# First sublayer of a two-layer decoder kernel: quantised experts in chunks of four tiles, with rows fetched by index

**Profile.** The page is one execution under the profiler, slowest core; times in us unless marked ns, Lnnn a source line. Parts: engine busy times, 40 slices in busy tenths (PEclk is TensorE's granted clock), DMA queues, the critical chain, the costliest instruction groups (busy, mean ns, idle before and its releaser), DMA issues. The chain is left out here.

```text
span 2735.6 us, 53162 instructions
## 1 busy us (share of the span) xinstructions
PE 2262.3 (83%) x16090; PEld 1884.1 (69%) x16090; DVE 1937.0 (71%) x5241; ACT 1677.2 (61%) x5944; POOL 875.2 (32%) x1072
## 2 busy tenths in 40 slices
PE   2221299999969999999569994899999899999966
PEld 1010289999847777777349994688888789999844
DVE  3876578888857777777587773899999735555544
ACT  3222288888846666666327773788888745555521
POOL 0433334434322222222235552555554201111010
PEclk9555699999989999999769997999999989999988
DMA  5101300000000000000337783111111010000000
GB/s 211 48 19 50 122 5 4 6 6 4 4 1 1 0 0 0 0 0 0 113 121 252 250 251 113 17 19 19 17 19 15 0 39 6 6 6 6 2 0 31
DMA packets 64760, 122.00 MB, mean 45 GB/s; under 512 B 11085, under 2 KB 51312, under 8 KB 62520
## 3 DMA queue, kind: packets, MB, share of 16 engines
q0 software_dynamic: 23568, 63.85, 8.7%
q1 hardware_dynamic: 41128, 57.40, 6.1%
HBM read 99.65 MB, written 24.18 MB: 45 GB/s over the span
## 5 line engine op out<-in xcount | busy, mean ns | idle before, releaser
L903 ACT ACTIVATE p<-bank,nm 128x128 f32<-128x128 f32 x896 | 319.5, 387 | 73.3 <-DVE nm L1076 73.3
L1227 POOL TENSOR_TENSOR work<-work 128x512 f32<-128x512 f32 x128 | 162.4, 1268 | 519.0 <-DVE work L1056 519.0
L146 PE MATMUL bank<-weights_b_r,qko_r 128*128 128x256 f32 x1792 | 287.3, 289 | 0.0
L146 PEld LDWEIGHTS bank<-weights_b_r,qko_r 128*128 128x128 f32 x1792 | 241.0, 191 | 15.9 <-issue 15.3
L146 PE MATMUL bank<-weights_a_r,qko_r 128*128 128x256 f32 x1280 | 235.2, 307 | 1.4 <-DVE qko_r L1070 1.4
L146 PE MATMUL bank<-weights_a_r,xT_hi 128*128 128x512 f32 (+1 forms) x512 | 204.0, 398 | 9.3 <-DVE xT_lo L1004 4.0
L1076 DVE TENSOR_REDUCE nm<-bank 128x4 f32<-128x512 f32 x256 | 164.9, 686 | 62.7 <-PE bank L760 62.7
L903 ACT ACTIVATION_READ_ACCUMULATOR p<-bank,nm 128x1 f32 x896 | 203.7, 227 | 0.0
L146 PE MATMUL bank<-weights_b_r,xT_hi 128*128 128x256 f32 (+1 forms) x640 | 191.7, 337 | 2.2 <-ACT qko L892 2.2
L146 PEld LDWEIGHTS bank<-weights_a_r,qko_r 128*128 128x128 f32 x1280 | 179.8, 191 | 17.4 <-issue 15.3
L760 PEld LDWEIGHTS bank<-qko 64*128 64x128 f32 x2048 | 125.1, 188 | 53.7 <-issue 53.0
(11 more groups left out here) (447 smaller groups left out, 6711.6 us busy)
## 6 DMA issues: line engine op xcount, KB each, us to landing
moe_out<-work SPq DMA_DIRECT2D x47, 256.0 KB, 2.7
weights_b<-l0a_wg_in SPq DMA_DIRECT2D x1, 2304.0 KB, 10.6
X<-x_in SPq DMA_DIRECT2D x1, 2048.0 KB, 17.7
weights_a<-l0x_wq_in SPq DMA_DIRECT2D x1, 2048.0 KB, 12.0
weights_a<-l0x_wo_in SPq DMA_DIRECT2D x2, 1024.0 KB, 18.8
weights_b<-l0f_wq_in SPq DMA_DIRECT2D x1, 2048.0 KB, 7.8
weights_a<-l0f_wo_in SPq DMA_DIRECT2D x1, 2048.0 KB, 14.0
moe_rows<-X SPq DMA_DIRECT2D x4, 512.0 KB, 3.0
```

The lines of the kernel that those rows point to most:

```text
L146: mm = nc.tensor.matmul(out, x, y, start=(first and n == 0), stop=(last and n == len(ops) - 1), **kw)
L903: e = nc.scalar.activation(p_buf(h, a)[:, b, :], PSs[a][:, b * P:(b + 1) * P], ACT.Exp, bias=B.nm[:, j:j + 1], accum_out=B.sums[:, h, j:j ...
L1227: nc.gpsimd.tensor_tensor(B.qr[:, :], B.t1[:, :], B.t2[:, :], ALU.add).then_inc(q_roped.sem, 1)
```

**Old kernel.**

| | before |
|---|---|
| median of 3 runs | 2736.93 us (2736.61 to 2737.83) |
| the profiled execution | 2737.35 us, span 2735.6 us |
| mean granted TensorE clock | 0.909 |
| TensorE busy | 83% |
| VectorE busy | 71% |
| ScalarE busy | 61% |
| GpSimd busy | 32% |

**Computes.**

```python
def _act_quant(x):
    s = 127.0 / jnp.clip(jnp.max(jnp.abs(x), axis=-1, keepdims=True), 1e-05)
    return jnp.clip(jnp.round(x * s), -128.0, 127.0) / s
def _weight_quant(w):
    s = 1.0 / jnp.clip(jnp.mean(jnp.abs(w)), 1e-05)
    return jnp.clip(jnp.round(w * s), -1.0, 1.0) / s
def _bitlinear(x, w, nw):
    xn = _rmsnorm(x, nw, BIT_EPS)
    return _ste(_act_quant(xn), xn) @ _ste(_weight_quant(w), w)
def _mlp(x, wg, wd, ng, nd):
    y = _bitlinear(x, wg, ng)              # 256 -> 2 x 128
    g, u = jnp.split(y, 2, axis=-1)
    return _bitlinear(jax.nn.silu(g) * u, wd, nd)   # 128 -> 256
```

**Patch.**

- The 16 shared tiles and the 1536 slots (12 tiles of 128 slots, each with rows of one expert or of two in halves) become seven chunks of four tiles, all in one block with the gate and the routing. Statistics of a chunk are four columns of one instruction.
- The shared rows are weighed, scaled and rounded while the gate is made.
- Instead of scattering rows into a zeroed buffer, the kernel inverts the slots: 32 products of one-hot matrices add up the token number of each slot, and a second 32 its gate. Twelve indirect DMAs fetch the rows of x by these token numbers.
- ScalarE writes the bf16 copies (subtracting the rounding constant) and scales the expert outputs by the gate of their slot. Row norms of the shared tiles use the squares that the gate needs anyway.
- The shared output is added to X in place. The 32 gathers at the end add the expert rows to X in the DMA; VectorE then only takes the statistics of the layer norm.

The removed lines are those of the listing above (`bit_units`, the scatters, the combination). The core of what is added:

```diff
+CH = 4
+SHARED, CHUNKS = T // CH, (T + SLOT_TILES) // CH
+SS, MS, RS, AM, MAG, INV, A, DQ = range(8)
...
+def tile_experts():
+
+    return [sorted({(s * P) // CAP_BIT, (s * P + P - 1) // CAP_BIT}) for s in range(SLOT_TILES)]
...
+    v.xw = part(at, SHARED * CH * D)
+    v.xin = part(at + SHARED * CH * D, SLOT_TILES * D)
...
+    v.ng = tiles(B.qko[:, 0:(SLOT_TILES + 1) * D], D)
+    v.nd = tiles(B.v[:, :, :].rearrange("p a n -> p (a n)")[:, 0:SLOT_TILES * F_BIT], F_BIT)
+    v.nd_shared = B.t1k
+    ring = lambda t, n: t.bitcast(BF16).rearrange("p (b n) -> p b n", b=n)
+    v.xq = ring(B.work[:, :], 4)
+    v.xqT = ring(B.p[:, 1, :, :].rearrange("p a n -> p (a n)"), 2)
+    v.hid = B.pT
+    v.hq = ring(B.ctx4[:, :], 2)
+    v.hqT = ring(B.qko[:, 3328:3840], 2)
...
+            nc.vector.tensor_scalar(v.stat[:, MS, 0:T], B.ssall[:, :], 1.0 / D, 1e-8, ALU.mult, ALU.add).then_inc(chip.zeros.sem, 1)
...
+            nc.gpsimd.tensor_tensor(v.stat[:, RS, 0:T], v.stat[:, MS, 0:T], chip.mhalf[:, 0:T], ALU.pow)
...
+    def x_rows(c):
+
+        return v.xw[:, c * CH * D:(c + 1) * CH * D] if c < SHARED else (
+            v.xin[:, (c - SHARED) * CH * D:(c - SHARED + 1) * CH * D])
...
+    def halves(c, j):
+
+        if c < SHARED:
+            return [(0, P, NW - 1)]
+        e = experts[(c - SHARED) * CH + j]
+        return [(0, P, e[0])] if len(e) == 1 else [(0, P // 2, e[0]), (P // 2, P, e[1])]
...
+            for c in range(SHARED, CHUNKS):
+                sp.wait_ge(*written(c + 1))
+                at = (c - SHARED) * CH
+                sp.dma_start(dram["outputs"][at * P:(at + CH) * P, :].rearrange("(t p) d -> p t d", p=P),
+                             v.out[:, at:at + CH, :]).then_inc(stored.sem, 16)
+            sp.wait_ge(*stored(16 * (CHUNKS - SHARED)))
...
+            def to_bf16(c):
+                act.wait_ge(*quant(c + 1))
+                if c >= 4:
+                    act.wait_ge(*turned(c - 3))
+                nc.scalar.activation(v.xq[:, c % 4, :], x_rows(c), ACT.Copy, bias=-ROUND).then_inc(quantb.sem, 1)
...
+            def row_squares(s):
+                if s % CH == 0:
+                    act.wait_ge(*rows_in[s // CH](16 * CH))
+                if s >= 2:
+                    act.wait_ge(*ss(s - 1))
+                nc.scalar.activation((B.junk, B.res)[s % 2][:, 0:D], v.xin[:, s * D:(s + 1) * D], ACT.Square,
+                                     accum_out=v.stat[:, SS, T + s:T + s + 1]).then_inc(ss.sem, 1)
...
+            def scale_out(c):
+                act.wait_ge(*down(c + 1))
+                act.wait_ge(*gates_made(c + 1))
+                for j in range(CH):
+                    s = (c - SHARED) * CH + j
+                    a = nc.scalar.activation(v.out[:, s, :], down_bank(j), ACT.Copy, scale=out_coef[:, s:s + 1])
+                a.then_inc(written.sem, 1)
...
+            clip_columns()
+            copy_hT(0)
...
+            def turn_xq(c):
+                pe.wait_ge(*quantb(c + 1))
+                if c:
+                    pe.wait_ge(*copied(c))
+                out = banks[0][:, :].bitcast(BF16)
+                for n in range(CH * KT):
+                    mm = nc.tensor.transpose(out[:, n * P:(n + 1) * P], v.xq[:, c % 4, n * P:(n + 1) * P], chip.ident_b[:, :])
+                mm.then_inc(turned.sem, 1)
...
+            def up_product(c):
+                pe.wait_ge(*copied(c + 1))
+                if c >= 2:
+                    pe.wait_ge(*hid(c - 1))
+                for j in range(CH):
+                    bank, at = up_bank(c, j)
+                    for lo, hi, e in halves(c, j):
+                        for k in range(KT):
+                            n = (KT * j + k) * P
+                            mm = nc.tensor.matmul(bank[lo:hi, at:at + 2 * F_BIT], v.xqT[:, c % 2, n + lo:n + hi], v.wgq[:, e, k, :],
+                                                  start=(k == 0), stop=(k == KT - 1))
+                mm.then_inc(up.sem, 1)
...
+            turn_xq(0)
+            up_product(0)
+            turn_xq(1)
+            up_product(1)
+            pe.wait_ge(*route(13))
+            positions(nc, pos, hot_b, chip, E).then_inc(chip.placed.sem, 1)
+            turn_xq(2)
+            up_product(2)
+            turn_xq(3)
+            pe.wait_ge(*slots_made(1))
+            for n in range(2 * T):
+                mm = nc.tensor.matmul(token_ps, v.on_lane[:, n, :], v.ids[:, n, :, :].rearrange("p v c -> p (v c)"),
+                                      start=(n == 0), stop=(n == 2 * T - 1), skip_group_check=True)
+            mm.then_inc(inverted.sem, 1)
+            pe.wait_ge(*slots_made(2))
+            for n in range(2 * T):
+                mm = nc.tensor.matmul(gate_ps, v.on_lane[:, n, :], v.gate_ids[:, n, :, :].rearrange("p v c -> p (v c)"),
+                                      start=(n == 0), stop=(n == 2 * T - 1), skip_group_check=True)
+            mm.then_inc(inverted.sem, 1)
+            up_product(3)
+            turn_hq(0)
+            down_product(0)
+            turn_hq(1)
+            down_product(1)
+            turn_hq(2)
+            down_product(2)
+            turn_hq(3)
+            turn_xq(4)
+            down_product(3)
+            up_product(4)
+            turn_xq(5)
+            up_product(5)
+            turn_xq(6)
+            up_product(6)
+            for c in range(SHARED, CHUNKS):
+                turn_hq(c)
+                down_product(c)
...
+            def weigh_x(c):
+                if c < SHARED:
+                    x, w = X[:, cols(c), :], v.ng[:, C:C + 1, :].broadcast_to([P, CH, D])
+                else:
+                    s = (c - SHARED) * CH
+                    dve.wait_ge(*ss(s + CH))
+                    x, w = in_tiles(x_rows(c), D), v.ng[:, s:s + CH, :]
+                nc.vector.tensor_tensor(in_tiles(x_rows(c), D), x, w, ALU.mult).then_inc(prod.sem, 1)
+
+            def largest_x(c):
+                dve.wait_ge(*prod(c + 1))
+                nc.vector.tensor_reduce(st(AM, c), in_tiles(x_rows(c), D), AX.X, ALU.max,
+                                        apply_absolute_value=True).then_inc(amax.sem, 1)
+
+            def mean_square(c):
+                nc.vector.tensor_scalar(st(MS, c), st(SS, c), 1.0 / D, 1e-8, ALU.mult, ALU.add).then_inc(ms.sem, 1)
+
+            def x_scales(a, b, n):
+
+                col = lambda k: v.stat[:, k, CH * a:CH * b]
+                dve.wait_ge(*amax(b))
+                nc.vector.tensor_tensor(col(MAG), col(AM), col(RS), ALU.mult).then_inc(mag.sem, 1)
+                dve.wait_ge(*mag(2 * n + 1))
+                nc.vector.tensor_scalar(col(MAG), col(MAG), 1e-5, None, ALU.max).then_inc(mag.sem, 1)
+                dve.wait_ge(*mag(2 * n + 2))
+                nc.vector.reciprocal(col(INV), col(MAG)).then_inc(inv.sem, 1)
+                if a < SHARED:
+                    nc.vector.tensor_scalar(col(DQ), col(MAG), 1.0 / 127.0, w_clip[:, NW - 1:NW], ALU.mult, ALU.mult)
+                else:
+                    s = (a - SHARED) * CH
+                    nc.vector.scalar_tensor_tensor(out=col(DQ), in0=col(MAG), scalar=1.0 / 127.0, in1=v.w_up[:, s:s + CH],
+                                                   op0=ALU.mult, op1=ALU.mult)
+                dve.wait_ge(*inv(n + 1))
+                nc.vector.scalar_tensor_tensor(out=col(A), in0=col(INV), scalar=127.0, in1=col(RS), op0=ALU.mult,
+                                               op1=ALU.mult).then_inc(coef.sem, 1)
+                dve.wait_ge(*coef(n + 1))
+
+            def round_x(c):
+                for j in range(CH):
+                    x = x_rows(c)[:, j * D:(j + 1) * D]
+                    q = nc.vector.tensor_scalar(x, x, one(A, c, j), ROUND, ALU.mult, ALU.add)
+                q.then_inc(quant.sem, 1)
...
+            def hidden(c):
+                dve.wait_ge(*silu(c + 1))
+                for j in range(CH):
+                    bank, at = up_bank(c, j)
+                    h = v.hid[:, c % 2, j * F_BIT:(j + 1) * F_BIT]
+                    m = nc.vector.scalar_tensor_tensor(out=h, in0=bank[:, at + F_BIT:at + 2 * F_BIT], scalar=one(DQ, c, j),
+                                                       in1=h, op0=ALU.mult, op1=ALU.mult)
+                m.then_inc(hid.sem, 1)
+                dve.wait_ge(*hid(c + 1))
+                s = (c - SHARED) * CH
+                w = v.nd_shared[:, :].unsqueeze(1).broadcast_to([P, CH, F_BIT]) if c < SHARED else v.nd[:, s:s + CH, :]
+                nc.vector.tensor_tensor(in_tiles(h_rows(c), F_BIT), in_tiles(v.hid[:, c % 2, :], F_BIT), w,
+                                        ALU.mult).then_inc(prod2.sem, 1)
...
+            def add_shared(c):
+                dve.wait_ge(*down(c + 1))
+                dve.wait_ge(*gates_made(c + 1))
+                for j in range(CH):
+                    t = CH * c + j
+                    m = nc.vector.scalar_tensor_tensor(out=X[:, t, :], in0=down_bank(j), scalar=one(8 + DQ, c, j), in1=X[:, t, :],
```

(220 more changed lines are left out.)

527 lines of the change are left out of this document (264 added, 263 removed).

**Forecast.** VectorE's order of many short instructions was taken to set the first sublayer's time. Outputs stored 80 us earlier, less 21 us lost in the combination, give 59 us saved: 2678 us, range 2656 to 2706.

**Outcome.** New time over old: 0.970, so faster.

The changed kernel took 2654.77 us (median of four, 2654.06 to 2655.88), against 2736.98 us (2736.61 to 2737.83) before: 0.970 of the time, 95% interval 0.9683 to 0.9716, 82 us less. The forecast was 2678 us.

What follows compares the result with a forecast made beforehand.

Steps and rivals of the forecast that it cites:

- VectorE bounds the units: In the two unit stages VectorE, busy 70.1 and 66.6 of 88 us each, sets the time by its many short instructions.
- VectorE's work of 100 us plus 28 us of waits: First sublayer up to stored outputs: 45 us shared chunks, 32 expert chunks, 23 routing, plus 28 waits; stored near 177, not 257.
- the combination gives 21 us back: End of first sublayer: 32 gathers with addition take 60 us instead of 40, plus one for landing, 21 us lost.
- The way to the other side: Last gathers: second sixteen additions each wait for the one before, adding 146 us, near 2824 us; chance of slower 0.06.

**Why the prediction was right in kind and wrong in size.**

The forecast was 59 us less (2678 us, at least 2656); the kernel became 82 us faster, 2654.77 us. The direction and the mechanism held. One step was mis-sized, VectorE's work and waits up to the gathers, so the saving there was put at 80 us where it was 106.9.

**What made the kernel faster.** The last 32 gathers, which close the first sublayer, start 106.9 us earlier (at 150.0 us, before at 256.9), and VectorE's line of instructions set that time. VectorE was busy 148 us between 48 us and that start before the change (0.2 in the gate, 11.4 in routing, 70.1 and 66.6 in the two runs of units) and is busy 83 us now, between 47 us and that start: 65 us less work; some 41 us more is time in which it stood idle before, 15 of them in the gate; 1 us is the earlier beginning. The largest single part is that a chunk's scales are made for four tiles in one chain of steps: with that alone undone the kernel took 2685.4 us, 30.6 more, and VectorE was busy 29.4 us more up to the gathers. The next is the work moved under the gate: with that alone undone it took 2665.2 us, and the gathers started 12.8 us later. The conversion to bf16 on ScalarE counts for little (put back on VectorE alone, 2655.8 us).

**Step that held: VectorE bounds the units.** The forecast read this from VectorE's 70 and 67 busy us out of 88. With the scales made tile by tile again, 29.4 us of added steps came out as 30.6 us of time. With the scales by tile, an idle gate and the conversion to bf16 on VectorE in one kernel, the gathers moved by 52.9 us, where the three put back singly moved them by 49.9. It does not hold one for one when work is shifted between engines: 7.9 us of conversions put back on VectorE moved the gathers by 3.9 only, since VectorE then waited less for ScalarE.

**Step that failed: VectorE's work of 100 us plus 28 us of waits.** The forecast let VectorE start at 48 us and the gathers at 177. Measured: busy 83.3 us between 47 and 141 us with 10.7 us idle, then 9 us for the last chunk's chain and its store, and gathers from 150.0. The work was 16.7 us too large and the waits 8.3 us too long. One us is the start at 47, and one the forecast's own sum, for 48, 100 and 28 make 176 and not 177: 27 us in all.

By the starts of its instructions in the trace after, a shared chunk costs VectorE some 9.3 us where the forecast had 11 (45 us for four), and an expert chunk some 8.6 where it had nearly 11 (32 us for three); that leaves some 20 us for the routing, where it had 23. The forecast names rates of the kernel before (0.42 us for a maximum over 256 columns, 0.21 for a step on one column) but not the single terms, so it stays open by which instructions each chunk came out too large. Two things in the trace make chunks cheaper than such rates: a maximum over 1024 columns lasts 1.21 us, not four times the 0.42 of 256 columns; and roundings of 128x256 that do not depend on each other last 0.347 us each but keep VectorE busy for 0.275 each (7.7 us for 28).

On this the Trainium skill ("VectorE: DVE Perf Modes", section "The TRN2 errata — SBUF-src ops pay a fixed extra latency per instruction") says that every instruction pays a fixed cost, so that one large tile pays it once and many small tiles pay it each, and gives (N + 151) / 0.96 ns for an f32 addition of two tensors of N columns. By that rule, as an estimate, 1024 columns would take 1224 ns and 4 columns 161 ns; the trace has 1217 and 158 for products of two tensors and so agrees. The same page (section "The DRAIN you can't avoid") says that the next instruction does not start before the pipeline is empty, and that one that is not held starts earlier. The trace agrees: a four-column instruction that does not need its predecessor's result starts 0.07 us behind one that lasts 0.18, so before its end, and one that needs it starts 0.20 us behind.

The waits were too long because the order of the seven chunks leaves VectorE little to wait for: at the products that invert the slots it waits 0.45 us, for the rows not at all. The forecast had expected these to show. Part of this comes from the overlap of shared and expert chunks: with the two kinds kept apart the gathers started 5.9 us later, the larger part of the 8.3 us if the forecast counted on no such overlap, but a small part of the 106.9; the kernel then took 2657.7 us, not clearly more than 2654.8.

**Step that held: the combination gives 21 us back.** The forecast put 20 us on the longer gathers and 1 on their landing. Adding rows to X inside the 32 gathers costs GpSimd 1.54 us for each instead of 0.95; from the first gather to the end of the sublayer it took 74.0 us instead of 51.3, a loss of 22.7 us. Of these 18.4 are the longer gathers and 4.3 lie behind the last one, so two errors partly cancel in the total, by luck: the longer gathers cost less than forecast, and the statistics that the second pass leaves to the end, some 3 us beside a landing 1.1 us later, were not in it. With gathers that only fetch, both rows of a tile in turn, and the additions on VectorE, the kernel took 2630.7 us, 24.1 less than as changed. The way to the other side, additions that wait for one another, did not come: a new gather began every 1.84 us in both halves.

**What stays open.** With scales by tile, an idle gate and conversions on VectorE all put back, the gathers started at 202.9 us; the remaining 54 us to 256.9 were not taken apart by a run. By the traces 28 us of it is VectorE's work (120.5 against 148 us busy) and some 25 its idle time. What differs beside it is products and maxima over four tiles in one instruction, roundings of 128x256 that lasted 0.51 us each in the shared run before and last 0.35 now, 12 full expert tiles in place of 16 of 96 rows, blocks run together that a barrier parted before, and waits of VectorE for ScalarE's gating and GpSimd's roots that came in nearly each of 32 units (22.5 us in all), where now four such waits for ScalarE's squares and GpSimd's roots are left (4 us). Their shares were not measured one by one.

**What to carry to other kernels.**

Where one engine runs a long line of short instructions, count its dependent steps first: a chain of five single-column steps cost nearly the same here as one on four columns (0.77 and 0.81 us), so make the statistics of several tiles in one chain. For such a line price independent instructions by the pitch at which they start, not by how long one lasts. An addition inside a gather was not free here: it was paid in the issuing engine's time (1.54 us instead of 0.95 for each gather), and where the gathers are back to back and VectorE idles beside them, fetch plainly and add there.

**What the runs showed that was not expected.**

- A gather of 128 rows of 1 KB with an addition occupies GpSimd 1.54 us and lands in 3.8 us; the same without takes 0.95 and 2.7. The forecast used this from a later layer, and it held for a stage in which nothing else ran.
- Sixteen additions into the same tiles in a second pass cost nothing beyond their issue: a new gather began every 1.84 us in both passes.
- The layers behind the first sublayer, alike in all eight kernels, took from 2423.6 to 2428.9 us in their traces. Why was not looked into. A difference of under 5 us between single runs of such a kernel says little; the start of a known instruction in the changed part says more.
- On VectorE the conversion of 1024 columns from f32 to bf16 took 0.69 us, on ScalarE 1.06 us.
